# Normalising the rows of the second block's projections on ScalarE instead of VectorE

### What is the reference?

```python
h = _layernorm(x, axis=-1) * (1 + ca) + sa
...
q = jnp.einsum('kd,bsd->bsk', W_Q, in_features).reshape(B, S, H, d_k)
k = jnp.einsum('kd,bsd->bsk', W_K, in_features).reshape(B, S, H, d_k)
v = jnp.einsum('vd,bsd->bsv', W_V, in_features).reshape(B, S, H, d_k)
q = _rope(q, THETA)
k = _rope(k, THETA)
```

### What was edited?

ScalarE now makes the normalised rows as x * rstd + (-mean * rstd), four tiles per chunk. VectorE makes the new `minus` = -mean * rstd once for all tiles, and its loop is only the rotation. ScalarE normalises chunks 0 and 1 at its start; chunk c + 2 is normalised between the second and the third high part of chunk c (`n == KD`, KD = 2), in the loop over the first six chunks.

```diff
+        minus = sb("minus", [P, TILES])
...
             @block.vector
             def _(dve):
-                credit(dve, s["normed"], s["rot"], s["low"])
-
-                def norm(c, u):
-                    need(dve, s["turned"], KD * (c - 1))
-                    for j in range(TPC):
-                        t = bass.ts(c * TPC + j, 1)
-                        n = dve.tensor_scalar(normed[:, u, j:j + 1, :], m.x[:, t, :], m.mean[:, t], m.rstd[:, t], ALU.subtract, ALU.mult)
-                    n.then_inc(s["normed"], 1)
+                credit(dve, s["rot"], s["low"])
+                dve.scalar_tensor_tensor(minus[:, :], m.mean[:, :], -1.0, m.rstd[:, :], ALU.mult, ALU.mult).then_inc(s["minus"], 1)
...
-                two_ahead_in_pairs(dve, CHUNKS, norm, rotate)
+                in_pairs(dve, CHUNKS, rotate)
 
             @block.scalar
             def _(act):
-                credit(act, s["ht"], s["high"], s["v"], *parts_out)
-                act.wait_ge(s["ones"], 1)
+                credit(act, s["normed"], s["ht"], s["high"], s["v"], *parts_out)
+                act.wait_ge(s["minus"], 1)
+
+                def norm(c, u):
+                    need(act, s["turned"], KD * (c - 1))
+                    for j in range(TPC):
+                        t = bass.ts(c * TPC + j, 1)
+                        n = act.activation(normed[:, u, j:j + 1, :], m.x[:, t, :], ACT.Identity, bias=minus[:, t], scale=m.rstd[:, t])
+                    n.then_inc(s["normed"], 1)
...
-                def high(c, u):
+                def high(c, u, norm_ahead=None):
                     for n in range(OUTS):
+                        if norm_ahead and n == KD:
+                            norm_ahead()
                         need(act, s["sum"], OUTS * c + n + 1)
                         need(act, parts_out[n], 16 * STORES * c)
                         act.copy(parts[:, n, 0, :], straight[:, n, :]).then_inc(s["high"], 1)
...
-                ahead_in_pairs(act, CHUNKS, scaled, high)
+                norm(0, 0)
+                norm(1, 1)
+                act.wait_ge(s["ones"], 1)
+                scaled(0, 0)
+                with act.Fori(0, CHUNKS // 2 - 1) as k:
+                    for u in range(2):
+                        scaled(k * 2 + u + 1, 1 - u)
+                        high(k * 2 + u, u, lambda: norm(k * 2 + u + 2, u))
+                scaled(CHUNKS - 1, 1)
+                high(CHUNKS - 2, 0)
+                high(CHUNKS - 1, 1)
```

More of the change, by code:

```diff
@@ L1713, in attention1_projections @@
         parts = sb("parts", [P, OUTS, 2, CHUNK], F16)
+        minus = sb("minus", [P, TILES])
         ones16 = b.q[0:SHIFT_ROWS, 0, 0, :]
-        with stage(nc, "a1", "w_in", "table_even", "table_odd", "ones", "ones16", "q_in", "normed", "turned", "ht", "mm", "v_mm", "rot", "sum", "high", "low", "v", "out_0", "out_1", "out_2", "out_3", "ones_in", "keys_in") as (block, s):
+        with stage(nc, "a1", "w_in", "table_even", "table_odd", "ones", "ones16", "q_in", "minus", "normed", "turned", "ht", "mm", "v_mm", "rot", "sum", "high", "low", "v", "out_0", "out_1", "out_2", "out_3", "ones_in", "keys_in") as (block, s):
             table_in, parts_out = (s["table_even"], s["table_odd"]), [s[f"out_{n}"] for n in range(OUTS)]
```

### What did one profiled run look like?

The page is one execution under the profiler, slowest core; times in us unless marked ns, Lnnn a source line. Parts: engine busy times, 40 slices in busy tenths (PEclk is TensorE's granted clock), DMA queues, the critical chain, the costliest instruction groups (busy, mean ns, idle before and its releaser), DMA issues. The chain is left out here.

```text
span 4396.1 us, 97513 instructions
## 1 busy us (share of the span) xinstructions
PE 3946.3 (90%) x39508; PEld 2250.5 (51%) x39508; DVE 3361.3 (76%) x5524; ACT 2556.9 (58%) x3441; POOL 1171.1 (27%) x958
## 2 busy tenths in 40 slices
PE   7999999589999979998967999999999999967996
PEld 4788888446665536665543323233333333334664
DVE  5688888678875468885588899999998988585544
ACT  3566666545544335553423667787888887734553
POOL 1123231367751067761032000000000000012552
PEclk9999999789999989999988889999999999977998
DMA  1011110033320033330036000000000000032444
GB/s 61 11 33 34 36 38 11 26 73 61 61 42 28 1 69 58 64 52 28 0 94 118 9 8 2 1 9 2 9 2 2 9 2 9 4 97 71 89 104 102
DMA packets 290356, 168.31 MB, mean 38 GB/s; under 512 B 204868, under 2 KB 281368, under 8 KB 289304
## 3 DMA queue, kind: packets, MB, share of 16 engines
q1 hardware_dynamic: 267320, 126.60, 13.3%
q0 software_dynamic: 13440, 21.24, 2.7%
q10 hardware_dynamic: 9184, 14.68, 1.0%
HBM read 79.44 MB, written 38.05 MB: 27 GB/s over the span
## 5 line engine op out<-in xcount | busy, mean ns | idle before, releaser
L2177 DVE TENSOR_REDUCE s_tops<-ps 128x2 f32<-128x1024 f32 (+3 forms) x1152 | 1252.1, 1132 | 144.6 <-PE ps L2063 103.5
L2146 ACT ACTIVATE s_weights<-ps 128x1024 f32<-128x1024 f32 (+3 forms) x1152 | 1093.7, 953 | 345.4 <-PE ps L2076 193.6
L2098 PE MATMUL ps<-s_weights,v_flat 128*32 128x256 f32 (+1 forms) x8704 | 695.1, 391 | 7.6 <-ACT s_o_t L2152 6.3
L2057 PE MATMUL ps<-keys,s_q 48*128 48x512 f16 (+3 forms) x2304 | 437.1, 377 | 44.3 <-DVE s_tops L2177 22.9
L2076 PE MATMUL ps<-s_q,keys 50*128 50x512 f16 (+3 forms) x2304 | 435.5, 375 | 45.4 <-DVE s_tops L2177 33.3
L2213 POOL CAST s_shift<-s_minus_top 128x16 f16<-128x16 f32 x32 | 6.3, 198 | 1432.4 <-DVE s_minus_top L2184 1432.4
L583 PE MATMUL ps<-a_qt,a_kt 128*128 128x256 f16 x3072 | 375.3, 273 | 3.8 <-POOL s_ones L538 3.8
L2076 PEld LDWEIGHTS ps<-s_q,keys 50*128 50x128 f16 x2304 | 112.1, 93 | 513.6 <-issue 249.5
L1209 PE MATMUL ps<-attention_w,la_yt 128*128 128x512 f16 x1152 | 289.2, 399 | 57.4 <-DMA la_yt<-la_y_parts 49.9
L1284 ACT ACTIVATE la_weights<-ps 128x1024 f32<-128x1024 f32 x124 | 126.9, 1023 | 349.1 <-PE ps L1199 349.1
L583 PEld LDWEIGHTS ps<-a_qt,a_kt 128*128 128x128 f16 x3072 | 300.8, 98 | 40.4 <-POOL s_ones L538 4.2
(11 more groups left out here) (364 smaller groups left out, 7311.7 us busy)
## 6 DMA issues: line engine op xcount, KB each, us to landing
ex_whole<-in_L_ffn_w_dram ACTq DMA_DIRECT2D x14, 1024.0 KB
qk_parts<-a_parts SPq DMA_DIRECT2D x64, 128.0 KB, 4.0
attention_w<-attention_split SPq DMA_DIRECT2D x3, 2048.0 KB, 7.4
keys<-qk_parts SPq DMA_DIRECT2D x48, 128.0 KB, 5.3
s_q<-qk_parts SPq DMA_DIRECT2D x48, 128.0 KB, 4.7
x<-in_x_dram SPq DMA_DIRECT2D x8, 512.0 KB, 9.0
la_table<-in_rotary_dram SPq DMA_DIRECT2D x64, 64.0 KB, 2.1
a_table<-in_rope_dram POOLq DMA_DIRECT2D x8, 512.0 KB, 5.4
```

Source lines behind the costliest of these rows:

```text
L2057: mm = pe.matmul(m.ps[:, bank, 0:width], b.q[rows(half, KEY_PARTS * L1_DH), place % 2, pair, t * P:(t + 1) * P], m.keys[rows(half, KEY_PAR ...
L2098: mm = pe.matmul(m.ps[h * QUAD:(h + 1) * QUAD, OUT, begin:end], m.v_flat[:, first:first + QUAD], weights[:, a % 2, h, begin:end], start=(k ...
L2146: act.activation(weights[:, a % 2, 2 * pair:2 * pair + 2, skip:CHUNK], m.ps[:, bank:end + 1, skip:CHUNK], ACT.Exp).then_inc(s["exp"], 1)
L2177: dve.tensor_reduce(tops[:, u % 2, :, i % 2, t, c], m.ps[:, bank:end + 1, 0:width], AX.X, ALU.max).then_inc(s["max"], 1)
```

### How long did it take before?

| what | value |
|---|---|
| median of 3 runs | 4392.91 us (4386.64 to 4395.05) |
| the profiled execution's own time | 4398.22 us |
| its span in the profile | 4396.1 us |
| granted TensorE clock, mean | 0.946 of full speed |
| PE busy (share of the span) | 3946.3 us (90%) |
| DVE busy | 3361.3 us (76%) |
| ACT busy | 2556.9 us (58%) |
| POOL busy | 1171.1 us (27%) |
| stage `a1`, first transposed tile's source to the next stage's first matmul | 2249.35 to 2366.20 us |

### Did it help?

The kernel needs nearly the same time, 0.24% less.

| | before | after |
|---|---|---|
| median | 4390.11 us (10 runs, 4383.85 to 4397.54) | 4380.63 us (10 runs, 4371.79 to 4386.09) |
| ratio, 95% interval | | 0.9976 [0.9966, 0.9985] |
| profiled execution's own time | 4398.22 us | 4382.52 us |
| its span | 4396.1 us | 4380.4 us |

The interval stands for 6.6 to 14.9 us less. In the profile the stage is measured from SyncE's first load in it to SyncE's first key load of the next stage: 117.15 us before (2249.02 to 2366.17) and 112.63 us after. That is 4.5 us of the 15.7 us by which the two spans differ.

The account below looks back on a forecast made before the run. The prediction took VectorE to bound the stage's loop. Removing five normalisations (-6.9 us) and delaying the first product (+0.6 us) gave -6.3 us, so 4392.9 us became 4386.6 us, range 4381 to 4392 us.

Parts of the forecast that it names:

- the start: Stage start: chunk 1's tiles on ScalarE stand ahead of the first scaling and push the first product back about 0.6 us.
- the time it counted from: Whole kernel before the change: 4392.9 us, from which 6.3 us was subtracted to give 4386.6 us.
- The main cause: Stage loop: VectorE is the limit, busy 82.6 of 85 us; without normalisations between rotations the period becomes 12.13 us.
- Within 0.2%: Whole kernel: time changes by no more than 0.2%, chance 0.70; faster by over 0.2% had 0.25, slower 0.05.
- The five normalisations: Stage loop, chunks 3 to 7: normalisations between VectorE's rotations go, 5 x 1.37 = 6.9 us saved.
- ScalarE takes the work for nothing in the loop: Before each third high part: about 2.05 us a chunk fits ScalarE's 2.01 us idle wait, delay some 0.1 us.
- The forecast sum of -6.3 us: Whole stage: -6.9 us in the loop plus 0.6 us at its beginning; stages behind shift as a whole, 0.14%.
- The rivals: Stage loop: ScalarE sets the pace, giving 4402 us (slower: chance 0.05), or stores and key loads shrink the gain (no chance given).
- ScalarE did not become the pacer: Judges the loop's slower case: ScalarE delays grow six periods by 1.5 us each, 4402 us; slower had chance 0.05.
- The stores: Stage loop: stores and key loads, issued by one queue, could fall behind a 12.13 us period and hold the high parts.

### Why the prediction missed by a little: the size of the start, and the time it counted from

**The main cause, and it was forecast.** The kernel became faster, 4380.63 us instead of 4390.11, because VectorE set the pace of this stage, and five normalisations of four tiles each left its path. From the first high part to the last the stage took 99.66 us before and 93.21 us after, and 99.64 and 93.24 us in second traces of both. With the same VectorE work put back as spare operations, while ScalarE kept the real ones, the same stretch took 99.38 us and the kernel 4388.51 us, where the kernel before took 4387.42 us beside it (ratio 1.0006 [0.9997, 1.0015]).

**The step that failed: the time it counted from.** The prediction took 4392.91 us, the median of three runs, as the kernel before and subtracted from it: 4386.6 us, with a range from 4381 us. The ten runs beside the changed kernel, those three among them, had a median of 4390.11 us, and further sets of 27, 25 and 11 runs 4387.42, 4389.65 and 4390.33 us. So the starting point was 3 to 5 us high. The measured 4380.63 us fell 6.0 us below the forecast and 0.4 us below the range. Of these 6.0 us the starting point is 2.8 us; the other 3.2 us are the measured difference, 9.5 us where 6.3 us were forecast, which is taken apart below. "Within 0.2%" was given 0.70, and the ratio came out 0.24% lower, with an interval of 0.15 to 0.34%. A range that starts from three runs has to carry their scatter too.

Two terms of the sum were off as well, and both the other way: the loop gave less than forecast and the start cost more.

**The five normalisations, forecast at 6.9 us, were worth 6.4 us.** The prediction multiplied 1.37 us, the difference of 13.50 and 12.13 us between first high parts. Over the five periods that lost a normalisation the mean was 13.57 us before and 12.26 us after, 1.31 us each. The 12.13 us was short: VectorE's own rotations of the same two chunks start 12.21 us apart (2325.62 and 2337.83 us). In the trace before, VectorE's next operation also starts 1.31 us after the first of the four tiles (2269.99 to 2271.30 us), although the four are listed with 1.40 us: successive operations overlap.

**ScalarE takes the work for nothing in the loop: right.** Its four tiles took 2.07 us and stand where it had waited 2.01 us for GpSimd's sum. The mean of one was 589 ns, as in the similar line before. The Trainium skill ("ScalarE: Activation LUTs", What ACT_TABLE_LOAD costs) gives 186 ns and 0.833 ns an element, and some 93 ns more for each pointer operand; an estimate from it for 256 elements and two pointers is 585 ns, and the trace agrees.

**The start, forecast at 0.6 us, cost 1.3 to 1.9 us.** This is the term that was mis-sized most. The forecast had ScalarE's eight tiles hold up the first product and nothing more. They pushed ScalarE's first scaling back by 0.47 us, and the first product started 0.49 us later in the stage; that much was foreseen. What was missed is TensorE's clock. Before, its transposes of chunks 0 and 1 ran without a gap, and the first four products took 7.03 us (7.70 us in a second trace). After, a gap of 0.67 us stands between them, and the products took 8.49 us (8.56 us). The stretch from 6 to 9 us into the stage in the trace before, and those from 6 to 9 and 9 to 12 us in the trace after; the granted clock is the third number from the end, ahead of the DMA share and GB/s:

```profile
2255.02:2258.02 3.00, 3.00 (x11) 1.80 (x10) 0.81 (x3) 1.55 (x2) 0.00 (x0) 0.89 0.47 164
```

```profile
2254.56:2257.56 3.00, 3.00 (x10) 1.97 (x9) 0.00 (x0) 1.60 (x3) 0.00 (x0) 0.50 0.51 152
2257.56:2260.56 3.00, 3.00 (x7) 1.34 (x6) 1.30 (x2) 0.00 (x0) 0.00 (x0) 0.81 0.15 30
```

Before, the clock already averaged 0.89 from 6 to 9 us into the stage; after, it was 0.50 there (1.2 GHz) and averaged 0.81 from 9 to 12 us. With chunks 0 and 1 normalised on VectorE again, the gap was gone, the products took 7.03 us and the stage 110.66 us instead of 112.63. With the gap widened to 2.91 us, by normalising chunk 1 behind the first scaling, the products took 9.04 us. With the gap of 0.67 us and the old work put back on VectorE they took 8.48 us. The Trainium skill ("TensorE: Matmul & The Clock Gate", What's actually happening) says that the clock's gate follows how busy the engine has been; that the clock rose later behind the gap (8.48 to 8.56 us in three traces, against 7.03 to 7.70 us in three without it) agrees. It also varied by itself: with the same gap and the stage's work begun 4.3 us later the products took 7.97 us, 0.27 us more than the slowest without a gap. So the direction is shown, and the size in one execution is partly chance.

**The forecast sum of -6.3 us.** By the traces the stage gave -4.5 us in the first pair and -5.0 us in the second. The timed executions gave -9.5 us [-14.9, -6.6] at first and a ratio of 0.9980 [0.9970, 0.9990], some -8.8 us, in a second comparison, whose interval reaches the second pair's -5.0 us. Part of this is the clock of the execution. Over the 126 timed executions whose clock was recorded, lines of one slope, with a level for each kernel in each set, give 2.34 us less for each 0.001 more of the mean granted clock. At a clock of 0.949 the changed kernel then took 4380.6 and 4381.2 us in its two sets and the kernel before 4386.6, 4387.6 and 4387.9 us in its three, 6.3 us apart with a standard error below 1 us. That this is the forecast 6.3 us is partly luck: the traces give the stage no more than 5 us. What is left, about 1.5 us, is in no trace and stays open. So is most of what two other changes gained: with the stage's work begun 4.3 us later the kernel took 4383.70 us and with chunk 1 normalised behind the first scaling 4379.47 us, some 3 and 6 us less than their stages, 116.44 and 115.17 us, explain beside the 4387.42 us of the kernel before.

**The rivals.** ScalarE did not become the pacer. The stores did fall behind once, as the prediction said they could: at 2312.09 and 2314.09 us two high parts had waited 2.19 and 1.38 us, put down to a store's landing. VectorE began the next chunk's rotation in its turn all the same, 12.21 us after this one's (2308.34 and 2320.55 us), so the wait cost nothing, and the changed kernel's second trace has no such wait.

### What carries over to other kernels?

Where one engine paces a loop, move its work to an engine that waits inside the same loop, and put it in the wait it already has: the move is then worth the time from the start of the moved work to the start of what follows it, once for each repetition (1.31 us here), as long as no other engine or queue takes over the pace. Keep the first pieces on the faster engine: the start has no such wait to hide in, and a gap in TensorE's first work can cost more by its clock than by its length (products 0.9 to 1.5 us longer here, and begun 0.5 us later). An effect of 0.1% is read from the stage in the trace; the whole time of a few runs scatters more than that, in the starting value as much as in the result.

### What did the runs show of the hardware that was not expected?

The same kernel's part behind the stage took 2029.9 and 2016.3 us in two traces, with a mean granted clock of 0.946 and 0.951 over the whole span, and the same part of the changed kernel 2019.2 and 2026.2 us with 0.949 and 0.946. A gap of 0.67 us between TensorE's first transposes went with first products that took 8.49 and 8.56 us in the two traces of the changed kernel; without the gap they took 7.03 and 7.70 us in the two traces of the kernel before.
